# A block diagonal made by four masked VectorE products in place of four copies on 32 lanes

**Trace summary.** How to read it: one execution, slowest core, us unless ns; L and a number is a source line. 1 busy time by engine, 2 the same in 40 slices (tenths; PEclk the granted TensorE clock), 3 DMA queues, 4 the chain that set the end, 5 groups by cost and what they waited for, 6 DMA issues and landing times.

```text
span 479.4 us, 16741 instructions
## 1 busy us (share of the span) xinstructions
PE 440.7 (92%) x6762; PEld 412.0 (86%) x6762; DVE 377.4 (79%) x1330; ACT 188.4 (39%) x516; POOL 333.8 (70%) x328
## 2 busy tenths in 40 slices
PE   2993878898999999999999999999999999999898
PEld 1463777897999999999999999989898999998797
DVE  5989999969988879696959698795959696946701
ACT  7649532421525252524242424334252524242331
POOL 6877877777777777777777777777777777771000
PEclk9996979998999999999999999999999999999899
DMA  7611121021121202020202020201112020100000
GB/s 262 213 25 47 18 54 14 15 57 20 28 51 26 51 13 61 14 62 12 61 12 61 12 61 13 61 12 40 34 23 52 13 61 12 28 15 21 2 18 1
DMA packets 21264, 19.84 MB, mean 41 GB/s; under 512 B 6080, under 2 KB 18016, under 8 KB 21232
## 3 DMA queue, kind: packets, MB, share of 16 engines
q1 hardware_dynamic: 10992, 14.15, 9.2%
q0 software_dynamic: 10240, 5.26, 7.5%
HBM read 16.23 MB, written 0.01 MB: 34 GB/s over the span
## 4 chain that ended last, share of the span: by engine, by line
POOL 69%; issue 20%; PE 7%; DVE 2%; DMA 1%; POOLq 0%; ACT 0%; DVEq 0%
POOL rows L414 69%; PE acc_first L809 2%; PE acc_z L836 1%; PE acc_second L819 1%; PE acc_z L845 1%; DMA rows<-in_tbl,ids_all 1%; DMA ids_all<-in_ids 1%; DVE diag L645 0%; DVE pairs L648 0%; PE acc_mlp L888 0%; DVE raw L627 0%; POOLq L111 0%; PE acc_second L976 0%; DVE pairs L664 0%; PE acc_mlp L879 0%
## 5 line engine op out<-in xcount | busy, mean ns | idle before, releaser
L414 POOL DMA_INDIRECT rows<-in_tbl,ids_all x320 | 332.9, 1040 | 99.2 <-issue 97.2
L809 PE MATMUL acc_first<-diag,pairs 128*63 128x108 f32 (+1 forms) x2048 | 132.6, 266 | 16.8 <-DVE pairs L664 16.0
L809 PEld LDWEIGHTS acc_first<-diag,pairs 128*63 128x63 f32 (+1 forms) x2048 | 105.5, 139 | 25.7 <-issue 12.3
L836 PE MATMUL acc_z<-trip,weights 127*128 127x128 f32 x832 | 101.2, 277 | 1.1 <-ACT weights L1024 0.7
L1065 ACT COPY trip<-acc_first 127x432 f32<-127x432 f32 x128 | 66.3, 518 | 81.3 <-PE acc_first L809 81.2
L836 PEld LDWEIGHTS acc_z<-trip,weights 127*128 127x128 f32 x832 | 96.4, 192 | 1.4 <-ACT weights L1024 0.9
L819 PE MATMUL acc_second<-diag,pairs 128*64 128x40 f32 (+1 forms) x2048 | 86.7, 219 | 0.0
L819 PEld LDWEIGHTS acc_second<-diag,pairs 128*64 128x64 f32 (+1 forms) x2048 | 83.2, 126 | 0.0
L645 DVE COPY diag<-raw 32x416 f32<-32x416 f32 x128 | 71.7, 560 | 3.4 <-DVE raw L627 0.2
L627 DVE STREAM_TRANSPOSE raw<-rows 128x832 f32<-128x832 f32 x16 | 28.5, 1784 | 57.4 <-DMA rows<-in_tbl,ids_all 57.2
L648 DVE TENSOR_TENSOR pairs<-raw 128x288 f32<-128x288 f32 (+8 forms) x288 | 71.4, 321 | 0.0
(11 more groups left out here) (128 smaller groups left out, 411.5 us busy)
## 6 DMA issues: line engine op xcount, KB each, us to landing
ids_int<-in_ids_small SPq DMA_DIRECT2D x17, 384.0 KB, 5.6
rows<-in_tbl,ids_all POOLq DMA_INDIRECT x320
trip<-trip SPq DMA_DIRECT2D x16, 108.0 KB
weights<-in_L_rec_W SPq DMA_DIRECT2D x2, 512.0 KB, 9.7
top<-in_W_top SPq DMA_DIRECT2D x2, 512.0 KB, 9.6
gram<-trip SPq DMA_DIRECT2D x16, 59.5 KB
pairs<-in_rows_small SPq DMA_DIRECT2D x1, 800.0 KB, 7.9
weights<-in_L_rec_W SPq DMA_DIRECT2D x1, 384.0 KB, 8.4
```

The costliest lines, as they stand in the source:

```text
L414: nc.gpsimd.indirect_dma_start(out=rows[t % 2][:, EMB * f:EMB * (f + 1)], out_offset=None, in_=tables[f], in_offset=bass.IndirectOffsetOnA ...
L809: ins = nc.tensor.matmul(acc_first[n % 2][lo:hi, FIELDS1 * G * x:FIELDS1 * G * (x + 1)], pairs[half % 2][:, t, lo:hi], diag[half % 2][:, t ...
L836: nc.tensor.matmul(acc_z[:, cols], weights1[0:FIRST, j, :], trip1[0:FIRST, j, cols], start=(j == 0), stop=False)
```

**Starting point.**

| | before |
|---|---|
| median of 3 runs | 481.85 us (481.12 to 486.14) |
| profiled execution, its own time | 481.1 us |
| span in the profile | 479.4 us |
| TensorE matmul busy | 440.7 us (92%) |
| VectorE busy | 377.4 us (79%) |
| GpSimd busy | 333.8 us (70%) |
| ScalarE busy | 188.4 us (39%) |

**Reference program.**

```python
def _cin_layer(x_prev, x0, W, b):
    return jnp.einsum('bik,bjk,hij->bhk', x_prev, x0, W) + b[None, :, None]
e = jnp.stack([tbl_0[ids[:, 0]], ..., tbl_25[ids[:, 25]]], axis=1)   # (2048, 26, 32)
x1 = _cin_layer(e, e, W1, b1)                                        # H1 = 128
x2 = _cin_layer(x1, e, W2, b2)                                       # H2 = 128
z = jnp.sum(jnp.concatenate([x1, x2], axis=1), axis=-1)
h = jnp.concatenate([z, dense_ctx], axis=1)
h = jnp.maximum(h @ W_top1 + b_top1, 0.0)
h = jnp.maximum(h @ W_top2 + b_top2, 0.0)
y = h @ W_top3
```

**Change tried.**

`diag[:, 0, ONE, :]` is one on a lane's own token and zero on the other three. The four copies of a half, each on the 32 lanes of one token, all 16 steps and 26 fields, become four products of `raw` with this mask, each on all 128 lanes, four steps and all four columns. The columns that stayed zero are now written with zero products. G and PIECES are both 4.

```diff
-        HALF_STEPS = G + 1 + NB_ + NA + PIECES
+        HALF_STEPS = PIECES + 1 + NB_ + NA + PIECES
...
-                    for g in range(G):
-                        lanes = slice(EMB * g, EMB * (g + 1))
-                        nc.vector.tensor_copy(diag[half % 2][lanes, :, 0:FIELDS, g], x[lanes]).then_inc(half_ready, 1)
+                    own_token = diag[half % 2][:, 0, ONE, :]
+                    for n in range(PIECES):
+                        at = slice(HALF // PIECES * n, HALF // PIECES * (n + 1))
+                        nc.vector.tensor_tensor(
+                            diag[half % 2][:, at, 0:FIELDS, :],
+                            x[:, at].unsqueeze(3).broadcast_to([P, HALF // PIECES, FIELDS, G]),
+                            own_token.unsqueeze(1).unsqueeze(1).broadcast_to([P, HALF // PIECES, FIELDS, G]),
+                            ALU.mult).then_inc(half_ready, 1)
```

**Predicted.** The prediction took GpSimd's row gathers to bound the kernel, with only the last tile's first half gaining from cheaper VectorE work: 481.85 - 0.15 = 481.7 us, range 480.0 to 483.3.

**Effect.** Slower: a run takes 2.5% more time than it did.

| | before | after |
|---|---|---|
| median | 481.49 us (478.91 to 486.14, 4 runs) | 492.63 us (492.44 to 492.80, 4 runs) |
| ratio, 95% interval | | 1.025 (1.0209 to 1.0291) |
| profiled execution, its own time | 481.1 us | 492.4 us |
| span in the profile | 479.4 us | 490.7 us |
| VectorE busy | 377.4 us | 371.7 us |

The kernel became 2.5% slower, although VectorE has 5.7 us less to do. (The ratio is taken over the fast runs alone, which leaves out the slowest of the four before.) From the page of the kernel after: busy times, the chain of waits by engine, and the rows of the gathers and of the new products (busy us, mean ns of one).

What follows compares the result with a forecast made beforehand.

Steps and rivals of the forecast that it cites:

- GpSimd's gathers set the pace, and VectorE's savings only lengthen its idle time: Steady state: gathers are 69% of the chain; VectorE already idles 13.3 us in three tiles, so its savings gain nothing there.
- Four products would fill about 2.1 us, one 584 ns, and VectorE would save 4.8 us in all: Each half: four products fill about 2,100 ns against 2.24 us for the copies, some 0.15 us saved, 4.8 us over 32 halves.
- The 0.15 us of the last tile's first half: Last tile: only its first half's saving lies on the path, so the kernel gains 0.15 us.
- The count of steps that TensorE waits for stays: Block diagonal of a half: TensorE waits for the same four steps as before, no change in time.
- Nothing moves in the gathers: Gathers beside VectorE keep their length: one took 0.94 us beside the copies, one 0.97 us beside the small products.
- The overlap of the products was counted as a gain: Four new products: 0.08 us of each is hidden behind the next, so they fill 4 x 584 - 3 x 80 = 2,100 ns.
- The strongest way to slower: Full-width products slow one gather in each of 32 halves, 1.24 us for 0.94: 9.6 us, hence 491.4 us; slower by over 1%: 5%.

**Why the prediction was wrong.**

Predicted were 481.7 us, within 480.0 to 483.3; measured were 492.63 us, 2.5% over the kernel before (1.0209 to 1.0291).

**The main cause.** GpSimd's row gathers set the pace of this kernel, and a gather can be held off while VectorE runs products of two tensors that overlap without a gap and with hardly another instruction between them. In the first and the 15th tile no one-hot compares stand between the products, and there the four copies on 32 lanes had been the gaps: each started 0.03 us after the one before had ended. The four full-width products overlap, so that VectorE was never empty for 7 us in a half, and 14 us in the first tile. Gathers of 9.33, 3.48 and 6.87 us came of it, where 0.94 us is the rule; the gathers that run beside these two tiles took 15.7 us more, all others 3.5 us less. Runs show it: with the copies put back in these two tiles alone the kernel took 481.57 us; with the products in these two alone, 494.66; and with all products kept, but a wait between the VectorE instructions of each half in these two tiles, 480.88 us, a ratio to the kernel before of 1.0005, and no gather over 1.35 us there.

Overlap by itself is not enough. In the tiles midway VectorE's instructions overlap for 19 us at a time, and 15 gathers beside one such stretch took at most 1.20 us; one-hot compares, which read one tensor, stand between the products there. And in the first tile itself one gather ran in 0.94 us in the middle of the overlapping products. Which gather is caught is open.

Step by step:

- *GpSimd's gathers set the pace, and VectorE's savings only lengthen its idle time.* Right. The gathers are 70% of the chain after the change, and VectorE's 5.7 us less brought nothing.
- *Four products would fill about 2.1 us, one 584 ns, and VectorE would save 4.8 us in all.* Right in the main: 2.09 us, 581 ns, and 4.8 us between the copies and the products (71.7 and 66.9 us busy), 5.7 us over all of VectorE. The 0.15 us of the last tile's first half was too small: that half took 7.00 us in place of 7.27.
- *The count of steps that TensorE waits for stays.* Right, it waits for the same number.
- *Nothing moves in the gathers, since gathers beside the copies and beside the small products took 0.94 and 0.97 us.* This step failed. The two gathers were looked at in a tile midway, where short compares stand between the products, and there the changed kernel has no trouble either (0.94, 1.20, 1.00 us). The tiles without compares were not looked at, and the trace of the kernel before had the sign: there, gathers already took 1.68, 1.85 and 1.94 us beside products that both kernels have.
- *The overlap of the products was counted as a gain,* 0.08 us hidden each time. It was the way to the loss: it closed the gaps that the gathers used, and with waits that opened them the loss was gone.
- *The strongest way to slower: a gather in each of 32 halves at 1.24 us in place of 0.94, 491.4 us.* Its time lies 1.2 us off the measured one, but by another road: not 0.3 us in each of 32 halves, but three long gathers in two tiles, so its nearness is chance. Slower by over 1% was given 5%.

Why do copies on 32 lanes leave gaps? In the traces, copies on changing lanes never overlapped (four in 2.24 us at 0.54 each), nor did products on changing groups of 32 lanes (four in 3.77 us, the next instruction 0.03 us later); products on all lanes did. The Trainium skill, page "VectorE: DVE Perf Modes", section "Two Vector instructions with no wait between them", says that an instruction whose operand starts in another group of 32 partitions than the last one's is held until every earlier Vector instruction has finished. The traces agree.

Gathers that take 9.33 us beside VectorE, and 0.94 us when it is given gaps, seem to share something with it. The Trainium skill, page "SBUF — State Buffer", section "Who interferes with whom", says that VectorE and GpSimd share a pair of ports, which a VectorE instruction takes in a 2-port mode, or with two SBUF inputs against a GpSimd instruction that reads SBUF; of the 2-port modes it says that the other is blocked for the whole instruction. The gathers here read their row numbers from SBUF, so this would fit. But they waited out far more than one instruction: 9.33 us, where the longest product beside it took 0.59 us. The same section also infers that a `tensor_tensor` does not hold up the making of a DMA's descriptors; here GpSimd's gathers took up to 9.33 us beside such products, and the measurement decides.

The ends of the long gathers show when they were let in. With a reduction of one tensor added behind the four new products, a held gather ended 0.90 us after the reduction began; in the changed kernel one ended 0.90 us after another such reduction began, and one 0.82 us after VectorE fell idle. So both a gap and an instruction that reads one tensor seem to let a gather in. The copies had both: they read one tensor and left gaps. Gaps alone do it: with products of two tensors on 32 lanes in their place, as far apart as the copies, the gathers that began beside them took 0.94 to 1.53 us. (Others still met the pair products, up to 4.12 us, and that kernel took 489.4 us.) That one-tensor instructions let gathers in would explain why the tiles with compares were spared, but no run took the compares out, so it is argued and not shown. One reduction in a half did not bring the time back either (495.0 us).

What stays open: whether it is the shared ports was not measured apart. Nor is it shown which gather is caught, and one-input instructions do not spare every gather: with the new products replaced in all tiles by one-input multiplications by a lane's number, gathers of 2.9 us stood in nearly every tile, one gather took 8.90 us although eight compares ran meanwhile, and the kernel took 560.8 us. With waits behind the four new products alone the kernel took 489.8 us, 1.014 (1.007 to 1.020) times the kernel before: gaps at one place gave back a part only, since a gather may come at another place. With a reduction ahead of the new products, which put them 0.5 us later, the longest gathers were 6.63 and 5.23 us and the kernel took 491.0 us: the moment at which the products meet a gather changes how long it is held, and did not end the holding.

**What to carry to other kernels.**

Where GpSimd's DMAs set the pace, an idle VectorE is not free to be filled at will: look for stretches in which its two-input instructions overlap without a gap (a group's start plus its time lies past the next group's start) and without other work between, and read how long the gathers take just there, and not in an average tile. If they stretch, try a wait behind each VectorE instruction of the stretch: it cost VectorE about 0.1 us each and gave back the whole 11 us here. Before counting a change as harmless, read the tiles that differ from the steady state, the first and the last ones, by themselves.

**What the runs showed of the hardware that was not expected.**

- Gathers issued by GpSimd took up to 9.33 us beside overlapping two-input VectorE products of at most 0.59 us each, though others ran in 0.94 us there; beside the same instructions with a wait between them all took 0.94 to 1.35 us.
- Several held gathers ended 0.82 us after VectorE's last product had ended, or 0.90 us after a reduction of one tensor had begun.
- Four multiplications of 128x416 float32 values by one number for each lane filled 1.9 us, less than any other form here. Gathers that began beside them took 2.0 us on average, beside the two-input products 1.16.
- A product of 32x416 values written at steps of 16 bytes took 0.91 us, one of 128x416 written without steps 0.58 us.
- A wait behind each instruction stretched nine small products from 2.23 to 3.24 us, 0.11 us each.
